# An epsilon column for the sums of squares, denominators on ScalarE, and four-tile products for the ninth offset and for q

**Profile.** How to read it: one execution, slowest core, us unless ns; L and a number is a source line. 1 busy time by engine, 2 the same in 40 slices (tenths; PEclk the granted TensorE clock), 3 DMA queues, 4 the chain that set the end, 5 groups by cost and what they waited for, 6 DMA issues and landing times.

```text
span 239.2 us, 5196 instructions; the slowest of 8 cores (230.0 to 239.2 us)
## 1 busy us (share of the span) xinstructions
PE 218.0 (91%) x1674; PEld 127.3 (53%) x1674; DVE 172.6 (72%) x486; ACT 150.4 (63%) x349; POOL 101.5 (42%) x85
## 2 busy tenths in 40 slices
PE   7589999999999999996999799599988977999994
PEld 4246436573654866673576474266753542564452
DVE  1065707386263477999999798669999998889963
ACT  0376339697684865893599698427451774696770
POOL 0011310536216164893996426801678764431000
PEclk9999989999899999999999999979999997999999
DMA  7965640321504200300006008281291011000202
GB/s 161 263 212 136 172 117 5 115 98 34 177 0 115 99 4 1 115 3 1 0 6 118 2 4 189 49 197 36 49 212 36 0 30 46 3 1 3 78 0 60
DMA packets 8542, 17.64 MB, mean 74 GB/s; under 512 B 788, under 2 KB 6084, under 8 KB 8516
## 3 DMA queue, kind: packets, MB, share of 16 engines
q1 hardware_dynamic: 8516, 17.31, 27.5%
HBM read 15.63 MB, written 1.68 MB: 72 GB/s over the span
## 4 chain that ended last, share of the span: by engine, by line
PE 50%; DVE 14%; DMA 14%; issue 9%; ACT 7%; POOL 3%; SPq 1%; DVEq 0%; ACTq 0%; POOLq 0%
DMA gate_sp<-gates_d 7%; PE ps L672 6%; PE ps L465 5%; DMA x_tile<-x_rows 5%; PE ps L692 5%; PE ps L445 5%; PE ps L485 5%; PE ps L658 3%; PE ps L682 2%; DVE gh L1541 2%; DVE gated L1222 2%; PE ps L541 2%; ACT th L839 2%; PE ps L501 2%; POOL rms_b L1106 2%
## 5 line engine op out<-in xcount | busy, mean ns | idle before, releaser
L1222 DVE SCALAR_TENSOR_TENSOR gated<-th,x_tile 128x448 f32<-128x448 f32 (+1 forms) x72 | 38.9, 581 | 20.1 <-ACT th L839 18.8
L839 ACT ACTIVATE th<-ps,b_half 128x448 f32<-128x448 f32 (+1 forms) x72 | 37.3, 600 | 5.5 <-PE ps L465 4.9
L1042 ACT ACTIVATE f<-ps,packed 128x448 f32<-128x448 f32 (+1 forms) x48 | 26.6, 584 | 11.0 <-PE ps L658 7.5
L1541 DVE SCALAR_TENSOR_TENSOR gh<-ps,eb_neg,gate_sp 128x448 f32<-128x448 f32 (+1 forms) x48 | 28.2, 616 | 7.1 <-DMA gate_sp<-gates_d 3.3
L445 PE MATMUL ps<-x_tile,packed 128*64 128x448 f32 (+1 forms) x128 | 25.0, 509 | 3.2 <-DMA x_tile<-x_rows 3.2
L485 PE MATMUL ps<-gated,packed 128*64 128x448 f32 (+1 forms) x128 | 26.0, 512 | 2.1 <-DVE den L1306 1.8
L1106 POOL TENSOR_TENSOR rstd_u<-var_u,exponent 112x8 f32<-112x8 f32 (+1 forms) x8 | 12.1, 1518 | 30.7 <-DVE var_u L1242 30.7
L672 PE MATMUL ps<-f,packed 64*64 64x448 f32 (+1 forms) x192 | 21.8, 543 | 1.7 <-issue 1.6
L692 PE MATMUL ps<-gh,packed 128*64 128x448 f32 (+1 forms) x96 | 20.5, 520 | 0.6 <-DVE gh L1541 0.5
L1106 POOL TENSOR_TENSOR rstd_ring<-var_h,exponent 112x8 f32<-112x8 f32 (+1 forms) x8 | 13.3, 1656 | 18.4 <-DVE var_h L1250 18.4
L1115 POOL TENSOR_TENSOR h_low<-h,h_high 128x448 fp32r<-128x448 f32 (+1 forms) x8 | 8.1, 1016 | 25.4 <-ACT h_high L827 17.1
(11 more groups left out here) (166 smaller groups left out, 507.3 us busy)
## 6 DMA issues: line engine op xcount, KB each, us to landing
x_tile<-x_rows SPq DMA_DIRECT2D x6, 672.0 KB, 6.8
gate_sp<-gates_d SPq DMA_DIRECT2D x6, 672.0 KB, 8.2
x_tile<-x_rows SPq DMA_DIRECT2D x6, 560.0 KB, 6.2
x_tile<-x_rows SPq DMA_DIRECT2D x4, 336.0 KB, 3.8
out<-out_t SPq DMA_DIRECT2D x12, 112.0 KB
gate_sp<-gates_d SPq DMA_DIRECT2D x2, 339.0 KB, 5.7
packed<-pack SPq DMA_DIRECT2D x1, 654.0 KB, 11.6
gate_sp<-raw_weights SPq DMA_DIRECT2D x1, 320.0 KB, 8.3
```

What stands on the lines that cost most here:

```text
L839: act.activation(th[g % TH_SLOTS][:, 0:n], bank(W2_B[s - 1][u], n), ACT.Tanh, bias=b2_half[:, u // 2:u // 2 + 1], scale=0.5).then_inc(th_s ...
L1042: act.activation(f1[k % 4][:, 0:n], bank(H1_B[f - 1][j], n), ACT.Relu, bias=cst("eb1")[:, j // 2:j // 2 + 1]).then_inc(f1_set, 1)
L1222: dve.scalar_tensor_tensor(by_tile(gated[g % GATED_SLOTS][:, 0:n]), by_tile(th[g % TH_SLOTS][:, 0:n]), 1.0, x_view(s, u), ALU.add, ALU.mul ...
L1541: dve.scalar_tensor_tensor(gh[k % 4][:, 0:n], bank(H2_B[f - 1][j], n), eb2_neg[:, j:j + 1], gate_sp[f % 2][:, j % 2 * (E // 2) + j // 2, 0 ...
```

**Starting point.**

- time, median of 3 runs: 238.4 us (236.71 to 238.59)
- the profiled execution's own time: 240.97 us
- its span (slowest core; cores 230.0 to 239.2): 239.2 us
- TensorE (PE) busy: 218.0 us, 91%
- weight loads (PEld), overlapping PE: 127.3 us, 53%
- VectorE (DVE) busy: 172.6 us, 72%
- ScalarE (ACT) busy: 150.4 us, 63%
- GpSimd (POOL) busy: 101.5 us, 42%
- chain that ended last: PE 50%, DVE 14%, DMA 14%, issue 9%, ACT 7%, POOL 3%

**Task.**

```python
t = _unfold3x3(x)
h1 = jax.nn.relu(jnp.einsum('bld,dc->blc', t, W1) + b1)
s = jax.nn.sigmoid(jnp.einsum('blc,cd->bld', h1, W2) + b2)
out = jnp.einsum('bld,dc->blc', t * s, W3) + b3
...
h = jnp.concatenate([cls_tok, out], axis=1)
a = layernorm(h)                      # eps 1e-5
q, k, v = rmsnorm(a, w_norm1) @ w_qkv # eps 1e-6, q and k through elu + 1
kv = jnp.einsum('bnhd,bnhm->bhdm', k, v)
z = 1.0 / (jnp.einsum('bnhd,bhd->bnh', q, k.sum(axis=1)) + EPS_ATTN)
a = a + jnp.einsum('bnhd,bhdm,bnh->bnhm', q, kv, z) @ w_out + b_out
h = h + a + rmsnorm(a, w_norm2)       # eps 1e-6
h = h + experts(layernorm(h))         # eps 1e-5, top 2 of 6
```

**Modification.**

- The ninth offset and q are computed in four 64x64 tiles of the array, each on half of the columns (`quarters`), with one set of weights in either half of the rows; the second half of the columns comes in with the two halves of the image swapped. The results of W1, W3 and q then lie in two neighbouring banks, so the other W1 and W3 products are issued in two halves of the columns too. W2's ninth product is made in two column halves with swapped weights; the output projection has a swapped copy of its weights for the second half of q.
- Squares are written with a scale, beside a 65th column per token group that holds the epsilon from the start; the sum over 65 goes straight to the power on GpSimd. The scale-and-add operations `scale_u`, `scale_b` and `scale_c` are gone; `scale_h` stays.
- Adding the attention's epsilon to the denominators moves from VectorE to ScalarE.
- All bank tables and the order of the calls on every engine are new; of the tables and the long lists only an example is shown, and the order of the loads.

```diff
+W1_STEP, W3_STEP, Q_STEP = 4, 12, 4
...
+EPS_U, SCALE_U = EPS_LN * EPS_RMS, ((1.0 + EPS_RMS) / C) ** 0.5
...
-        ("w1", 6 * C), ("b1", 1), ("b2", 5), ("b3", 1), ("norm1", 1), ("rb1", 1), ("eb1", 3), ("eb2", 6),
+        ("w1", 5 * C), ("b1", 1), ("b2", 5), ("b3", 1), ("norm1", 1), ("rb1", 1), ("eb1", 3), ("eb2", 6),
...
+W2_W = 4 * P + 3 * C
...
-W1_B = (0, 1, 3, 6, 2, 3, 3, 5)
+W1_B = (0, 0, 2, 4, 0, 0, 2, 2)
...
+        tok_eps = [TOP_TILE, NT_MAX * 2, C + 1]
+        sq_a = sb("sq_a", tok_eps)
...
-        kv_o = ring("kv_o", IMAGES, [P, P])
+        kv_o = ring("kv_o", IMAGES, [P, 3 * C])
...
+        def quarters(width):
+            for part in range(2):
+                for row in range(2):
+                    yield row, row ^ part, part, slice(part * width // 2, (part + 1) * width // 2)
+
+        def split(b, n, p0=0, p1=P):
+            return ps[p0:p1, b:b + 2, 0:n // 2]
+
+        def in_two(ap):
+            return ap.rearrange("p (b c) -> p b c", b=2)
+
         def unit_count(s, u):
             return UNITS * (s - 1) + u
 
         def w3_count(g):
 
             s, u = g // UNITS, g % UNITS
-            return 10 * s + (10 if u == UNITS - 1 else u + 1)
+            return W3_STEP * s + (W3_STEP if u == UNITS - 1 else u + 1)
...
-            load_tall(1); load_pack(0); load_flat(1); load_tall(2); load_raw("w2"); load_flat(2); load_pack(1)
-            load_raw("ew1"); load_pack(2); load_pack(3); load_tall(3); load_flat(3); load_tall(4); load_flat(4)
-            load_tall(5); load_flat(5); load_flat(6); load_tall(6); load_flat(7); load_tall(7); load_tall(8)
-            load_flat(8); save_gates(1); spread_gates(1); save_gates(2); spread_gates(2); save_gates(3)
...
+            load_pack(0); load_tall(1); load_flat(1); load_tall(2); load_raw("w2"); load_flat(2); load_raw("ew1")
+            load_pack(1); load_pack(2); load_pack(3); load_tall(3); load_flat(3); load_tall(4); load_flat(4)
+            load_tall(5); load_flat(5); load_tall(6); load_flat(6); load_flat(7); load_tall(7); load_tall(8)
+            load_flat(8); save_gates(1); spread_gates(1); save_gates(2); spread_gates(2); store_out(1); save_gates(3)
...
-                for img in range(2):
-                    dst = by_tile(bank(b, nt * TILE, 64 * img, 64 * img + 64))
-                    if m < 4:
-                        pe.matmul(dst, cst("w1", m * C, (m + 1) * C), x_view(s, 2 * m + img), start=(m == 0), stop=False)
-                    else:
-                        pe.matmul(dst, cst("w1", (4 + img) * C, (5 + img) * C), x_view(s, UNITS - 1), start=False,
-                                  stop=True).then_inc(w1_done, 1)
+                if m < 4:
+                    for part in range(2):
+                        for img in range(2):
+                            rows = x_view(s, 2 * m + img)[:, part * nt // 2:(part + 1) * nt // 2]
+                            pe.matmul(by_tile(bank(b + part, nt // 2 * TILE, 64 * img, 64 * img + 64)),
+                                      cst("w1", m * C, (m + 1) * C), rows, start=(m == 0), stop=False)
+                else:
+                    at = x_layout(s)[2]
+                    for row, img, part, cols in quarters(nt * TILE):
+                        pe.matmul(bank(b + part, nt // 2 * TILE, 64 * img, 64 * img + 64), cst("w1", 4 * C)[half(row)],
+                                  x_tile[s % 2][half(row), at + cols.start:at + cols.stop],
+                                  start=False, stop=True).then_inc(w1_done, 1)
...
-                for term, (weights, data) in enumerate(PART_TERMS):
-                    w, src = w2_parts[weights][:, m * P:(m + 1) * P], h1_parts[s % 2][data][:, 0:n]
-                    if m < 4:
+                if m < 4:
+                    for term, (weights, data) in enumerate(PART_TERMS):
+                        w, src = w2_parts[weights][:, m * P:(m + 1) * P], h1_parts[s % 2][data][:, 0:n]
                         for img in range(2):
                             mm = pe.matmul(bank(W2_B[s - 1][2 * m + img], n), w[half(img)], src[half(img)],
                                            start=(term == 0), stop=(term == last_term))
                             if term == last_term:
                                 mm.then_inc(s_done, 1)
-                    else:
-
-                        mm = pe.matmul(bank(W2_B[s - 1][8], n), w, src, start=(term == 0), stop=(term == last_term))
-                        if term == last_term:
-                            mm.then_inc(s_done, 2)
+                else:
+                    for part in range(2):
+                        cols, at = slice(part * n // 2, (part + 1) * n // 2), m * P + part * C
+                        for term, (weights, data) in enumerate(PART_TERMS):
+                            mm = pe.matmul(ps[:, W2_B[s - 1][8], cols], w2_parts[weights][:, at:at + P],
+                                           h1_parts[s % 2][data][:, cols], start=(term == 0),
+                                           stop=(term == last_term))
+                        mm.then_inc(s_done, 1)
...
-                for img in range(2):
-                    dst = bank(W3_B[s - 1], n, 64 * img, 64 * img + 64)
-                    if m < 4:
-                        src = gated[unit_count(s, 2 * m + img) % GATED_SLOTS]
-                        pe.matmul(dst, cst("w3", m * C, (m + 1) * C), src[:, 0:n], start=(m == 0),
-                                  stop=False).then_inc(w3_done, 1)
-                    else:
-                        src = gated[unit_count(s, UNITS - 1) % GATED_SLOTS]
-                        pe.matmul(dst, cst("w3", (4 + img) * C, (5 + img) * C), src[:, 0:n], start=False,
-                                  stop=True).then_inc(w3_done, 1)
+                if m < 4:
+                    for part in range(2):
+                        for img in range(2):
+                            src = gated[unit_count(s, 2 * m + img) % GATED_SLOTS]
+                            mm = pe.matmul(bank(W3_B[s - 1] + part, n // 2, 64 * img, 64 * img + 64),
+                                           cst("w3", m * C, (m + 1) * C), src[:, part * n // 2:(part + 1) * n // 2],
+                                           start=(m == 0), stop=False)
+                            if part == 1:
+                                mm.then_inc(w3_done, 1)
+                else:
+                    src = gated[unit_count(s, UNITS - 1) % GATED_SLOTS]
+                    for row, img, part, cols in quarters(n):
+                        pe.matmul(bank(W3_B[s - 1] + part, n // 2, 64 * img, 64 * img + 64), cst("w3", 4 * C)[half(row)],
+                                  src[half(row), cols], start=False, stop=True).then_inc(w3_done, 1)
...
-                pe.matmul(bank(Q_B[r - 1], n), cst("wq"), u_a[:, 0:n], start=True, stop=True).then_inc(q_done, 1)
+                for row, img, part, cols in quarters(n):
+                    pe.matmul(bank(Q_B[r - 1] + part, n // 2, 64 * img, 64 * img + 64), cst("wq")[half(row)],
+                              u_a[half(row), cols], start=True, stop=True).then_inc(q_done, 1)
...
                 for k in range(nt):
+                    swap = 0 if k < nt // 2 else C
                     mm = pe.matmul(ps[0:tw, WO_B[t - 1], k * P:(k + 1) * P], q_s[:, k * tw:(k + 1) * tw],
-                                   kv_o[image_of(t)][:, :], start=False, stop=(k == nt - 1))
+                                   kv_o[image_of(t)][:, swap:swap + P], start=False, stop=(k == nt - 1))
...
-            warm(0); w1(1, 0); w1(1, 1); w1(1, 2); warm(1); w1(1, 3); w1(1, 4); w1(2, 0); w1(2, 1); w1(2, 2); w2(1, 0)
-            w2(1, 1); w2(1, 2); pe.wait_ge(th_set, 1); w2(1, 3); w1(2, 3); w1(2, 4); pe.wait_ge(th_set, 7); w3(1, 0)
...
-                act.activation(h1[s % 2][:, 0:n], bank(W1_B[s - 1], n), ACT.Relu, bias=cst("b1")).then_inc(h1_set, 1)
+                act.activation(in_two(h1[s % 2][:, 0:n]), split(W1_B[s - 1], n), ACT.Relu, bias=cst("b1")).then_inc(h1_set, 1)
...
-                act.activation(dst[:, :, 0:TILE], by_tile(bank(W3_B[s - 1], nt * TILE)), ACT.Identity,
+                act.activation(dst[:, :, 0:TILE].rearrange("p (b k) c -> p b k c", b=2),
+                               split(W3_B[s - 1], nt * TILE).rearrange("p b (k c) -> p b k c", c=TILE), ACT.Identity,
                                bias=cst("b3")).then_inc(h_set, 1)
...
+            def square(dst, src, scale, tw, g):
+                return act.activation(dst[0:tw, 0:g, 0:C], src.rearrange("p (g c) -> p g c", c=C), ACT.Square,
+                                      scale=scale)
...
-                act.activation(sq_a[0:tw, 0:nt * P], ps[0:tw, XT_B[r - 1], 0:nt * P], ACT.Square).then_inc(sqa_set, 1)
+                square(sq_a, ps[0:tw, XT_B[r - 1], 0:nt * P], SCALE_U, tw, 2 * nt).then_inc(sqa_set, 1)
...
-                act.activation(eq[:, 0:n], bank(Q_B[r - 1], n), ACT.Relu, scale=-1.0).then_inc(nq_set, 1)
```

(197 more changed lines are left out.)

483 lines of the change are left out of this document (211 added, 272 removed), and 16 rows, old and new, of the table W2_B.

**Effect.** Run time went down by 2.5%.

The changed kernel takes 234.08 us (median of 20 runs, 231.22 to 238.24) against 238.85 us (median of 20) for the kernel before, and the ratio is 0.9752 with a 95% interval of 0.9716 to 0.9788: 2.5% faster, some 5.9 us. The medians differ by less, 4.8 us, because they take in every execution, while a ratio leaves out slow ones (a die at a lower clock, or over 1.5% above the kernel's fastest), of which the profiled one of 236.57 us is one.

What follows compares the result with a forecast made beforehand. No single limit: TensorE is full from 60 to 80 us, VectorE nearly so in 100 to 120 and 180 to 200 us. 4.8 - 1 + 2 = 5.8 us off 238.4 gives 232.6 us, range 227 to 238.

Steps and rivals of the forecast that it cites:

- The main cause: TensorE, busy for all of 60 to 80 us: dropping half-zero work in the ninth offset and q shortens the end by 4.8 us.
- The size of a product's saving: W1's ninth, W3's ninth and q on TensorE: each saves about 0.4 us a step, together 1.2 us a step.
- The share that counts: TensorE's saturated stretch: of some 8 us saved over the kernel, only about four steps' worth, 4.8 us, shortens the end directly.
- The charge of 1 us: Other W1 and W3 products halved into two banks: columns unchanged, 1 us charged for the extra instructions.
- The step that missed: VectorE: 32 small operations go, some 9 us, about half in stretches it fills, part given back; 2 us gained.
- The rival: In-order queues laid out anew: a gate transfer or bank release awaited too early stops TensorE, 243 us; slower by over 1%: 0.11.

**Why the prediction was right, and where its terms were off.**

The prediction was 232.6 us with a range of 227 to 238 us, 5.8 us off the time before. The kernel took 234.08 us, and was 5.9 us off by the ratio (0.9752 of 238.85). The direction, the range and the cause held. That the size came out so near is in part luck: the gain from the products was put too low and that from VectorE too high, and the two errors made up for each other.

- **The main cause, as predicted: TensorE has less to do in the stretch where it is full.** The ninth offset of W1 and W3 and q no longer multiply by half-zero weights over all 128 rows, but run as four products at once on four 64x64 quarters of the array. With all products put back as they were, and every other part of the change kept, the kernel took 240.93 us, at a ratio of 1.0022 to the kernel before: the gain was gone. With only the four tiles taken away, the banks, the column halves and the swapped data kept, the time rose to 237.78 us (ratio 0.9892). The product that joins the sums of k and v of the first image, called the first join here, ends a stretch in which TensorE has no gap from 30 us on; it then came at 82.6 us instead of 79.3.
- **The size of a product's saving, forecast at about 0.4 us a step.** Six full steps of W3's ninth took 3.6 us against 5.7 us without the tiles, 0.35 us a step, and the other two kinds saved the same within 0.1 us over the six. The Trainium skill, "TensorEngine Tiling (Array Packing)", section "Key Properties", says that different tiles can carry out weight loads and matmuls in parallel. By that rule the trace agrees: the same 48 matmuls of 224 columns were busy 3.6 us when they read 64 rows and 5.7 us when they read 128.
- **The share that counts, forecast as four steps' worth, 4.8 us, in the full stretch.** The saving up to the first join of k and v was 4.0 us (83.3 us with the old products on a core at a clock of 0.998, 79.3 us with the new at 1.000, in the same orders). It was 4.1 us at the second join (153.3 and 149.2 us) and 4.4 us at the end (229.6 and 225.2 us, on the same two cores). So it is made early and kept, and the products of the later steps add only some 0.4 us. Over all cores at 0.998 or more in all executions the medians at the end were 229.9 us (5 cores) and 224.6 us (40 cores), 5.3 us apart.
- **The charge of 1 us for halving the other W1 and W3 products was wrong.** Sixteen matmuls of half the columns took 1.66 us where eight whole ones took 1.66, and 32 took 3.03 where 16 took 3.01. What was not priced is W2's ninth product in two halves. In the chains of work up to the first join it took 0.86, 0.68 and 0.86 us against 0.80, 0.63 and 0.61 us whole, 0.36 us more for three steps. From 30 us on these chains show 10.2 us for the ninth offset of W1 and W3 and for q whole and 5.3 us in four tiles, 4.9 us less. With W2's 0.4 us more and with 0.3 us by which the changed kernel enters the stretch later (30.6 against 30.3 us), some 4.2 of the 4.9 us should be left at the join, and 4.0 were measured.
- **The step that missed: 2 us from VectorE's small operations.** The changed kernel with the 24 scale operations put back took 233.88 us, at a ratio of 0.9783 against 0.9752: 0.3% more, within the noise. Four of its six cores near full clock took 224.7 to 224.9 us, at most 0.3 us over the changed kernel's median of 224.6. VectorE was busy 3.5 us more between 90 and 210 us, less than its idle time there, which in the new orders was 11.7 us. That VectorE had worked 19.3 of the 20 us from 180 to 200 us did not mean that an operation less ends the stretch earlier. The same 24 operations taken out of the kernel before gave 1.0% (ratio 0.9897), 0.8 us at full clock. What they are worth was not the same in every kernel.
- **The rival, that new orders lose time through a wait placed too early, at 243 us.** The orders alone, with every function as before, took 239.92 us at a ratio of 1.0011 (0.9972 to 1.0049), so the loss that was feared did not come. At full clock they cost 0.8 us (231.4 against 230.6 us), which the forecast had at nothing. New bank tables were needed all the same, since the three four-tile products each hold two neighbouring banks.
- **The sum of the parts, at full clock.** The medians of all cores that were granted 0.998 or more of the full clock were 230.6 us for the kernel before, 231.4 us with the new orders, 229.9 us with the epsilon column and the denominators on ScalarE added, and 224.6 us for the changed kernel. So the products gave 5.3 us where the forecast had 4.8 - 1 = 3.8, and all the rest 0.7 us where it had 2. The step of 1.5 us for VectorE's 32 operations rests on five cores, and the ratios, 1.0011 and 1.0022, do not show it.
- **What stays open.** With all products undone the ratio was 1.0022, with only the tiles undone 0.9892, a difference of 1.3% beyond both intervals. At full clock the two hardly differ: medians of 229.9 and 229.5 us over the cores at 0.998 or more. Most of the difference goes with the granted clock: over ten executions each, the median core was granted 0.986 in the one and 0.993 in the other, and 0.985 in the kernel before beside either. What raises it is not known. That halved products do is not enough of an answer, since the kernel before with the epsilon column alone, all products whole, was granted 0.992. The denominators' move to ScalarE was not tried by itself; VectorE waits 1.9 us for them in the changed kernel.

**What to carry to other kernels.**

A product against half-zero weights paid for the zeros here. Where both halves of the rows need the same weights, split the columns and run four quarter products at once: it cut 5.7 to 3.6 us over six steps, and splitting other products of 448 columns into two of 224 to fit the banks cost nothing. Price a saving by the engine that is full without a gap up to the next milestone: of the products' saving 4.0 us were there at the first join and 4.4 us at the end. An engine that is busy nine tenths of a stretch, as VectorE here, may still have room for all that one takes away. Compare cores with the same granted clock: W3's ninth product read as 6.1 us on a core at 0.972 and as 5.5 us on one at 0.999, in one and the same execution.

**What the runs showed of the hardware that was not expected.**

- Twice as many matmuls at half the columns took the same time (3.03 and 3.01 us for the same columns), although each has its own weight load; the loads' busy time, from 124.6 to 141.3 us for the whole change on the cores at full clock, went up without lengthening them.
- One operation on 112x8 elements, the mean square's scaling, took between 133 and 1193 ns before the change (core 2), while its like for the second variance had a mean of 167 ns. In the timelines the long ones end with an operation of GpSimd on whole tokens. Here is the kernel before, core 2 (start us, us, engine, line):

```profile
169.82 1.04 POOL L1188 TENSOR_TENSOR w_b<-w_b,mean_b 112x512 f32<-112x512 f32 x1 [0.46 <-DVE mean_b L1370]
170.31 0.59 DVE L1346 TENSOR_SCALAR ms_b<-sums_b 112x8 f32<-112x8 f32 x1
```

and the changed kernel with the scale operations back, core 1:

```profile
174.59 1.30 POOL L1208 TENSOR_TENSOR g_b<-h,packed 112x512 f32<-112x512 f32 x1
...
175.38 0.53 DVE L1392 TENSOR_SCALAR ms_b<-sums_b 112x8 f32<-112x8 f32 x1
```

GpSimd's operation ends at 170.86 and 175.89 us, VectorE's at 170.90 and 175.91 us. These two cores have 16 such operations. The twelve that took 0.20 us or more each ended 0.02 to 0.04 us after a GpSimd operation on whole tokens (112x512 or 113x256 elements), and the four that took 0.13 to 0.17 us had no such operation beside them. That GpSimd's operation holds VectorE's fits every case, and then most of the 3.5 us that six of them were busy in the kernel before was waiting. No run moved the one away from the other, so it is not shown.
